# Another order of the matmul groups in a step of two attention layers of a four-layer gated transformer block

## The chip, the cores and the metric

One core of a Trainium2 chip runs the whole program in one launch. The metric is device time in microseconds (us). Durations inside the program come from one profiled execution.

## What is computed

`x` has shape (2, 1024, 256), that is 2048 rows in 16 row tiles of 128 rows; the context has shape (2, 77, 256). Four layers follow each other, each a gated cross attention on the context and a gated feed-forward part. Only two of them matter here, the attention of layer 1 and of layer 3, which have the same form (16 heads of width 16, 77 keys):

```
x = x + tanh(g_xattn[1]) * L1_xattn(layernorm(x), ctx, ctx, Wq, bq, Wk, bk, Wv, bv, We, be)
    q = (Q @ Wq + bq).reshape(B, L, H, E)      # H = 16 heads, E = 16
    k = (K @ Wk + bk) ; v = (V @ Wv + bv)      # 77 keys
    scores = einsum('blhe,bshe->bhls', q, k)
    A   = softmax(scale * scores, axis=-1)
    out = einsum('bhls,bshd->blhd', A, v)
    out = out @ We + be
```

Layer 3 is the same with its own weights. Each row tile has 16 x 77 = 1232 scores a row.

## The kernel before

The program is written engine by engine. Each engine has its own list of stages (attention 0, feed-forward 0, attention 1, and so on), and all engines meet between two stages. Inside a stage the engines are tied by semaphores: a counter is raised by the instruction that finishes something, and the reader waits for a value. Each engine runs its instructions in the order in which the code gives them, so that order is the schedule. There is no scheduler.

The attention stages of layers 1 and 3 are `att_tensor` (TensorE), `att_scalar` (ScalarE) and `att_vector` (VectorE). Each is a loop over steps t = -1 to 17; a step works on several row tiles at once, as a pipeline. `pipeline` writes the first and last steps out and puts the middle ones into a hardware loop. `has(t)` says whether row tile t exists (0 to 15), so that the first and last steps lack some parts. In step t TensorE does, before the change, in this order:

1. "xn transposes" (L336, 2 matmuls against the identity): the normalised rows of tile t+1 are turned.
2. "scores 0, 1" (L1107): query times keys of tile t. The 1232 columns are in three pieces (heads 0-5, 6-11, 12-15), each in its own PSUM bank (0, 1, 2). Query and keys are split into a high and a low part, so each piece takes three products (hi hi, lo hi, hi lo). Piece 1 is cut into 154 and 308 columns and so has six matmuls.
3. "on transposes" (L336, 2): the attention output of tile t-2, `onorm`, is turned. It waits for `on_ready`, raised by VectorE's L1280.
4. "prob transposes 0" (L336, 4), "scores 2" (L1107, 3), "prob transposes 1" (4) and "2" (2): the ten blocks of 128 probabilities of tile t-1 are turned.
5. "project" (L1131, L1132): the turned output of tile t-2 times `Wo`, plus the bias row, into bank 7.
6. "queries" (L1120): the query of tile t+1.
7. "values" (L1149): turned probabilities times values of tile t-1, ten products in the program, into bank 5 or 6.

The profile counts a 4-byte matmul of L1120, L1131 and L1149 as two rows, so that queries are x8, project is x4 and one more, and values x20.

What is turned and the queries share two PSUM banks, 3 and 4 (`TR34`), taken in turn. One filling of a bank is a unit, and a step has six: xn, on, prob 0, prob 1, prob 2, queries. ScalarE copies the first five to SBUF (`take`, L347: 0.37 us for 256 columns, 0.59 us for 512). From the sixth, ScalarE writes the high part of the query (`take_query_high`, L1197) and VectorE the low part (`take_query_low`, L1232). Each raises `tr_copied`. Before a unit is filled, TensorE waits until the unit two before it, the last in the same bank, has been copied:

```
def queries(p, unit):
    pe.wait_ge(s["tr_copied"], unit)          # the turned xn is there
    wait(pe, s["tr_copied"], tr.n - 1)        # the bank is free
```

VectorE's step: for each score piece a maximum (L1243) and a subtraction that empties the bank (L1244), `ln_apply` (L303) and `ln_stats` (L288, L290, L293) for later tiles, the gated residual of tile t-2 out of bank 7 (L1270), `take_query_low` (L1232), and at last the reciprocal and the scaling of the output of tile t-1 (L1279, L1280), which raises `on_ready`. ScalarE's step: the five copies, `take_query_high`, the exponential of tile t (L1212). In layer 3 ScalarE and GpSimd also split expert weights for the last stage (L809, L815).

Of the kernel before, what the change touches and what calls it, by code (L numbers as in the profile page):

```python
# [82 lines left out]
def has(t):  # L83

    return not isinstance(t, int) or 0 <= t < T


def wait(eng, sem, value):

    if not (isinstance(value, int) and value <= 0):  # L90
        eng.wait_ge(sem, value)
# [21 lines left out]
def flamingo(nc, x_in, ctx_t, ctx_r, gates, tables, attn_in, bias_rows, fp4_in, ffn1_in, ffn2_in, moe_in,  # L113
             v_pairs, out):
    with ExitStack() as stack:
# [57 lines left out]
        def rounded(name, base, word, shape):  # L173

            return nc.alloc_sbuf_tensor_at(name, shape, F32R, offset=base + 4 * word)
# [77 lines left out]
        def link(dve, instruction):  # L253
            instruction.then_inc(chain, 1)
            dve.wait_ge(chain, chain_n.up())

        def settle(eng, taken=vector_waits_taken):

            eng.sem_inc(taken, 1)
# [22 lines left out]
        def xt(t):  # L282
            return x[:, bass.ds(t * D, D)]
# [3 lines left out]
        def ln_stats(dve, t, slot, s, twice=False):  # L287
            link(dve, dve.bn_stats(st[:, slot, :], xt(t)))  # L288
            settle(dve)
            link(dve, dve.bn_aggr(mv[:, slot, :], st[:, slot, :]))  # L290

            mul, add = (1.0 + EPS, EPS * EPS) if twice else (1.0, EPS)
            dve.tensor_scalar(ve[:, slot:slot + 1], mv[:, slot, 1:2], mul, add, ALU.mult,  # L293
                              ALU.add).then_inc(s["stat_ready"], 1)
# [30 lines left out]
        def led(t):  # L325

            return isinstance(t, int) and t < 2
# [32 lines left out]
        qT_hi = [rounded(f"qT_hi{k}", work_at, at[0] + k * D, [P, KD, P]) for k in range(2)]  # L360
        assert at[0] + 2 * D <= 8960 - 2 * D
        xT_hi = [rounded(f"xT_hi{k}", work_at, 2 * D + k * D, [P, KD, P]) for k in range(2)]
        xT_lo = [rounded(f"xT_lo{k}", work_at, 8960 - 2 * D + k * D, [P, KD, P]) for k in range(2)]
# [720 lines left out]
        def three(a, b):  # L1084

            return (a[0], b[0]), (a[0], b[1]), (a[1], b[0])
# [7 lines left out]
        def att_tensor(pe, l):  # L1094
            s, tr = a_s[l], Count()
            no, nt, vw = len(OUT_BANKS[l]), H * WIDTH[l] // P, VW[l]
            row = {1: 0, 3: 4}[l]

            def scores(t, p, j):
                h0, h1 = SCORE_BANKS[j]  # L1100
                wait(pe, s["s_read"], 3 * t - 2 + j)
                col = (t // TB) * HK + h0 * SK
                parts = [(k, max(h0, 8 * k), min(h1, 8 * k + 8)) for k in range(KD)
                         if max(h0, 8 * k) < min(h1, 8 * k + 8)]
                for k, a, z in parts:
                    for i, (q_, key) in enumerate(three((qT_hi[p], xT_lo[p]), (kb_hi[l], kb_lo[l]))):
                        last = pe.matmul(bank[j][:, (a - h0) * SK:(z - h0) * SK], q_[:, k, :],  # L1107
                                         key[:, bass.ds(col + (a - h0) * SK, (z - a) * SK)],
                                         start=(k, a, z) == parts[0] and i == 0,
                                         stop=(k, a, z) == parts[-1] and i == 2, skip_group_check=True)  # L1110
                last.then_inc(s["s_ready"], 1)

            def queries(p, unit):

                pe.wait_ge(s["tr_copied"], unit)
                wait(pe, s["tr_copied"], tr.n - 1)
                dst = bank[TR34[tr.odd]]
                for j in range(KD):
                    for k in range(KD):
                        last = pe.matmul(dst[:, j * P:(j + 1) * P], Wq[l][:, k, j * P:(j + 1) * P], xnT[p][:, k, :],  # L1120
                                         start=j == 0 and k == 0, stop=j == KD - 1 and k == KD - 1,
                                         skip_group_check=True)
                last.then_inc(s["tr_filled"], 1)
                tr.up()

            def project(t, unit):

                pe.wait_ge(s["tr_copied"], unit)
                wait(pe, s["y_read"], t - 2)
                for k in range(nt):  # L1130
                    pe.matmul(bank[7][:, 0:D], onormT[:, k, :], Wo[l][:, k, :], start=k == 0, stop=False)  # L1131
                pe.matmul(bank[7][:, 0:D], ones3[:], brow[:, row * D:(row + 1) * D], start=False,  # L1132
                          stop=True).then_inc(s["y_ready"], 1)

            def values(t, p, units):

                v0 = ((t - 1) // TB) * KT * 3 * vw
                chunks = 0
                for g, k, a, z in value_items(l):
                    mine = [w[1] for w in value_items(l) if w[0] == g]  # L1140
                    h0, a0 = OUT_BANKS[l][g][0], tile_heads(k)[0]
                    if k == mine[0]:

                        wait(pe, s["on_ready"], no * (t - 1) + g - 1)
                    if k // 4 == chunks:
                        pe.wait_ge(s["tr_copied"], units[chunks])
                        chunks += 1
                    dst = bank[5 + (g + 1 - p) % 2][:, (a - h0) * vw:(z + 1 - h0) * vw]
                    last = pe.matmul(dst, probT[:, k, :],  # L1149
                                     Vb[l][:, bass.ds(v0 + (k * 3 + a - a0) * vw, (z - a + 1) * vw)],  # L1150
                                     start=k == mine[0], stop=k == mine[-1], skip_group_check=True)
                    if k == mine[-1]:
                        last.then_inc(s["o_ready"], 1)

            def step(t, p):
                if has(t):
                    pe.wait_ge(s["tr_copied"], tr.n)
                if has(t + 1):
                    pe.wait_ge(s["xn_ready"], t + 2)
                    transposes(pe, s, tr, [(xn[1 - p][:, k * P:(k + 1) * P], P) for k in range(KD)], TR34)  # L1160
                    xn_unit = tr.n
                if has(t):
                    scores(t, p, 0)
                    scores(t, p, 1)
                if has(t - 2):
                    pe.wait_ge(s["on_ready"], t - 1)
                    transposes(pe, s, tr, [(onorm[:, k * P:(k + 1) * P], P) for k in range(nt)], TR34)
                    on_unit = tr.n
                units = []
                for j in range(3):  # L1170
                    if has(t) and j == 1:
                        scores(t, p, 2)
                    if has(t - 1):
                        if j == 0 and isinstance(t, int) and t == 1:
                            pe.wait_ge(pads_zero, {1: 4, 3: 6}[l])
                        if j == 0:
                            pe.wait_ge(s["exp_done"], t)
                        transposes(pe, s, tr, [(prob[1 - p][:, k * P:(k + 1) * P], P) for k in range(*PT_CHUNKS[j])],
                                   TR34)
                        units.append(tr.n)  # L1180
                if has(t - 2):
                    project(t, on_unit)
                if has(t + 1):
                    queries(1 - p, xn_unit)
                if has(t - 1):
                    values(t, p, units)

            pipeline(pe, -1, step, [(tr, 2 * UNITS)], T + 1, AHEAD)
            end_stage(pe, "pe")

# [30 lines left out]
        def att_vector(dve, l):  # L1221
# [5 lines left out]
            def take_query_low(dst, hi):  # L1227
                src = bank[TR34[tr.odd]]
                tr.up()
                dve.wait_ge(s["hi_done"], his.up())  # L1230
                for j in range(KD):
                    last = dve.scalar_tensor_tensor(dst[:, j, :], src[:, j * P:(j + 1) * P], qb[l][:, j:j + 1],  # L1232
                                                    hi[:, j, :].bitcast(F32), ALU.add, ALU.subtract)
                last.then_inc(s["tr_copied"], 1)

            def step(t, p):
# [28 lines left out]
                    shift(2)  # L1265
                if has(t + ahead) and not led(t + ahead):
                    ln_stats(dve, t + ahead, (p + ahead) % 2, s)
                if has(t - 2):
                    dve.wait_ge(s["y_ready"], t - 1)
                    dve.scalar_tensor_tensor(xt(t - 2), bank[7][:, 0:D], gate, xt(t - 2), ALU.mult,  # L1270
                                             ALU.add).then_inc(s["y_read"], 1)
                if has(t + 1):
                    take_query_low(xT_lo[1 - p], qT_hi[1 - p])
                if has(t - 1):
                    for g, (h0, h1) in enumerate(OUT_BANKS[l]):
                        n = h1 - h0
# [1072 lines left out]
```

## Time and profile before

| | us |
|---|---|
| median of 3 runs | 1183.05 |
| their range | 1179.28 to 1186.84 |
| the profiled execution | 1186.84 |
| its span, first to last instruction | 1185.1 |
| TensorE busy in it | 1069.5 (90%) |
| VectorE busy | 806.2 (68%) |
| ScalarE busy | 519.9 (44%) |

The profiled execution is the slowest of the three. 1.74 us of it lie outside the span. The mean granted TensorE clock is 0.957 of full speed. The attention of layer 1 takes some 289 to 412 us from the span's start, that of layer 3 some 730 to 865 us.

### The profile page before, as it was taken

To read this page: it belongs to the slowest core of one execution; us is meant where nothing else is said; L and a number is where in the kernel's file an instruction comes from. 1 tells how busy PE (TensorE), PEld (TensorE's weight loads), DVE (VectorE), ACT (ScalarE), POOL (GpSimd) and SP (SyncE) were. 2 spreads that over 40 slices of the span, in tenths; PEclk is the share of its full clock that TensorE was granted. 3 is DMA by queue.
4 is the path that set the end of the run, shared out by engine and by line. 5 is a ranking of instruction groups with operands and counts; after the bars stand their busy time and mean duration, and the time that the engine had idled before them with its cause. 6 is when DMAs were issued, how large, how long until landed. Compare 5 with 4: busy or idle time off the path is not lost. (4 is left out here: it accounts for less than half of the span.)

```text
span 1185.1 us, 18809 instructions
## 1 busy us (share of the span) xinstructions
PE 1069.5 (90%) x6180; PEld 911.8 (77%) x6180; DVE 806.2 (68%) x1816; ACT 519.9 (44%) x1190; POOL 165.2 (14%) x224
## 2 busy tenths in 40 slices
PE   4785799998899979987999986999969999999998
PEld 3564477776899958877888865899947888888887
DVE  5687889976788645447878766888538565565454
ACT  3555544432555545444555521566524423333222
POOL 2231000000112041031000012033115000010000
PEclk9978899999899969989999999999979999999999
DMA  9301010001000000000000041000012122121221
GB/s 294 72 1 39 1 11 1 1 1 71 1 1 0 1 12 1 1 1 1 1 1 0 1 170 57 1 1 0 1 29 71 46 72 72 55 80 44 64 81 36
DMA packets 30373, 41.18 MB, mean 35 GB/s; under 512 B 13615, under 2 KB 19577, under 8 KB 29414
## 3 DMA queue, kind: packets, MB, share of 16 engines
q1 hardware_dynamic: 29437, 39.63, 10.7%
q10 hardware_dynamic: 873, 0.72, 0.3%
q8 instruction: 37, 0.61, 0.2%
q14 instruction: 26, 0.21, 0.1%
HBM read 37.80 MB, written 2.54 MB: 34 GB/s over the span
## 5 line engine op out<-in xcount | busy, mean ns | idle before, releaser
L298 POOL TENSOR_TENSOR rstd<-ve,mhalf 128x1 f32<-128x1 f32 x128 | 81.0, 633 | 780.0 <-DVE ve L293 780.0
L347 ACT COPY work<-psum 128x256 f32<-128x256 f32 (+2 forms) x256 | 105.1, 434 | 183.8 <-PE psum L336 176.4
L336 PE MATMUL psum<-ident,work 128*128 128x128 f32 (+1 forms) x656 | 111.2, 292 | 43.2 <-DVE work L303 10.0
L336 PEld LDWEIGHTS psum<-ident,work 128*128 128x128 f32 (+1 forms) x656 | 81.6, 150 | 63.8 <-issue 14.3
L2054 DVE TENSOR_TENSOR work<-psum,work 128x512 f32<-128x512 f32 x68 | 46.9, 690 | 85.1 <-ACT work L1991 85.0
L1994 ACT CAST h_hi<-work 128x512 fp32r<-128x512 f32 x68 | 42.2, 621 | 115.3 <-DVE work L2059 104.9
L1471 PE MATMUL psum<-early,work 128*128 128x352 f32 x256 | 85.1, 489 | 6.7 <-ACT zone L478 4.0
L1921 PE MATMUL psum<-x_hi,ew_hi 128*128 128x512 f32 (+1 forms) x272 | 87.3, 403 | 2.6 <-ACT work L1991 2.6
L1921 PE MATMUL psum<-x_lo,ew_hi 128*128 128x512 f32 (+1 forms) x272 | 84.5, 392 | 0.0
L1921 PE MATMUL psum<-x_hi,ew_lo 128*128 128x512 f32 (+1 forms) x272 | 84.5, 392 | 0.0
L1931 PE MATMUL psum<-ew_hi,h_hi 128*128 128x256 f32 x272 | 76.5, 281 | 5.2 <-DVE x L2074 3.8
L1471 PEld LDWEIGHTS psum<-early,work 128*128 128x128 f32 x256 | 50.6, 203 | 34.4 <-issue 5.5
L1931 PE MATMUL psum<-ew_hi,h_lo 128*128 128x256 f32 x272 | 76.3, 280 | 0.0
L1931 PE MATMUL psum<-ew_lo,h_hi 128*128 128x256 f32 x272 | 76.1, 280 | 0.0
L1149 PEld LDWEIGHTS psum<-zone,work 128*128 128x128 f32 x640 | 74.5, 193 | 0.6 <-issue 0.3
L1149 PE MATMUL psum<-zone,work 128*128 (+2 forms) x640 | 74.5, 273 | 0.0
L1991 ACT ACTIVATE work<-psum 128x512 f32<-128x512 f32 x68 | 40.7, 598 | 76.8 <-PE psum L1921 76.8
L1326 PE MATMUL psum<-zone,work 128*128 128x256 f32 (+1 forms) x320 | 71.7, 379 | 0.0
L2064 DVE TENSOR_TENSOR h_lo<-work,h_hi 128x512 fp32r<-128x512 f32 x68 | 48.6, 714 | 31.7 <-ACT h_hi L1994 31.6
L1326 PEld LDWEIGHTS psum<-zone,work 128*128 128x128 f32 x320 | 59.6, 190 | 7.4
L1371 ACT ACTIVATE work<-psum,small 128x77 f32<-128x77 f32 x256 | 62.3, 366 | 5.6 <-DVE small L1401 5.6
L1783 DVE TENSOR_TENSOR r_lo<-work,r_hi 128x512 fp32r<-128x512 f32 x32 | 28.6, 895 | 50.7 <-ACT r_hi L1732 50.7
(255 smaller groups left out, 2574.6 us busy)
## 6 DMA issues: line engine op xcount, KB each, us to landing
work<-expert_shares SPq DMA_DIRECT2D x64, 256.0 KB, 3.2
early<-in_experts_in SPq DMA_DIRECT2D x1, 6528.0 KB, 18.4
x<-in_x_in SPq DMA_DIRECT2D x4, 512.0 KB, 7.0
early<-in_W_in SPq DMA_DIRECT2D x2, 1024.0 KB, 6.0
out_x<-x SPq DMA_DIRECT2D x3, 512.0 KB, 4.5
early<-in_Wk SPq DMA_DIRECT2D x1, 1024.0 KB, 6.3
early<-in_Wq SPq DMA_DIRECT2D x1, 1024.0 KB, 8.8
zone<-in_Wv SPq DMA_DIRECT2D x1, 1024.0 KB, 13.6
```

Source lines behind the costliest of these rows:

```text
L298: pool.tensor_tensor(rstd[:, slot:slot + 1], ve[:, slot:slot + 1], mhalf[:, 0:1], ALU.pow).then_inc(s["rstd_ready"], 1)
L336: last = pe.transpose(dst[0:rows, at:at + n], src, ident[0:n, 0:n])
L347: act.copy(dst, src).then_inc(s["tr_copied"], 1)
L1149: last = pe.matmul(dst, probT[:, k, :], Vb[l][:, bass.ds(v0 + (k * 3 + a - a0) * vw, (z - a + 1) * vw)], start=k == mine[0], stop=k == min ...
L1326: pe.matmul(bank[6 + p][:, 0:D], probT2[p][:, k, :], vo[:, bass.ds(v0 + k * D, D)], start=k == 0, stop=False, skip_group_check=True)
L1371: last = act.activation(prob[p][:, h * SK:(h + 1) * SK], bank[j][:, (h - h0) * SK:(h - h0 + 1) * SK], ACT.Exp, bias=nmx[:, h:h + 1])
L1471: last = pe.matmul(bank[c][:, 0:HALF], xnT[1 - p][:, k, :], wguT[:, k, c * HALF:(c + 1) * HALF], start=k == 0, stop=k == 1)
L1921: last = pe.matmul(bank[2 * which + e % 2][:], weights(w, e, which, k), a[:, k, cols], start=n == 0, stop=n == len(passes) - 1)
L1931: last = pe.matmul(bank[6 + j // 2][:, (j % 2) * D:(j % 2 + 1) * D], h[slot(e)][:, j * P:(j + 1) * P], weights(w, e, 2), start=e == 0 and ...
L1994: act.copy(h_hi[slot(e)][:], hf[e % 2]).then_inc(s["hi_done"], 1)
L2054: ins = dve.tensor_tensor(esg[e % 2] if e < NE else hf[0], bank[2 + e % 2][:], esg[e % 2], ALU.mult)
L2064: dve.tensor_tensor(h_lo[slot(e)][:], hf[e % 2], h_hi[slot(e)][:].bitcast(F32), ALU.subtract).then_inc(s["h_ready"], 1)
```

## The change

Three moves, in both layers. On TensorE, "scores 1" is issued after the on transposes rather than before them; "queries" is issued before "project" rather than after it. On VectorE, `take_query_low` stands before the gated residual rather than after it. ScalarE's code is the same, and so are the units and their order, every semaphore and every buffer.

```
@@ att_tensor, step
                 if has(t):
                     scores(t, p, 0)
-                    scores(t, p, 1)
                 if has(t - 2):
                     pe.wait_ge(s["on_ready"], t - 1)
                     transposes(pe, s, tr, [(onorm[:, k * P:(k + 1) * P], P) for k in range(nt)], TR34)
                     on_unit = tr.n
                 units = []
                 for j in range(3):
-                    if has(t) and j == 1:
-                        scores(t, p, 2)
+                    if has(t) and j < 2:
+                        scores(t, p, j + 1)
                     if has(t - 1):
...
                         units.append(tr.n)
+                if has(t + 1):
+                    queries(1 - p, xn_unit)
                 if has(t - 2):
                     project(t, on_unit)
-                if has(t + 1):
-                    queries(1 - p, xn_unit)
                 if has(t - 1):
                     values(t, p, units)
@@ att_vector, step
+                if has(t + 1):
+                    take_query_low(xT_lo[1 - p], qT_hi[1 - p])
                 if has(t - 2):
                     dve.wait_ge(s["y_ready"], t - 1)
                     dve.scalar_tensor_tensor(xt(t - 2), bank[7][:, 0:D], gate, xt(t - 2), ALU.mult,
                                              ALU.add).then_inc(s["y_read"], 1)
-                if has(t + 1):
-                    take_query_low(xT_lo[1 - p], qT_hi[1 - p])
```

TensorE in step 2 of layer 1, before the change. `kb_hi`, `kb_lo` are the keys, `qT_hi`, `xT_lo` the query, `ident` the identity; what a row waits for stands in brackets.

```order
L1107 MATMUL psum<-kb_hi_55,xT_lo_65 128x462
L1107 MATMUL psum<-kb_hi_55,qT_hi_61 128x154 [waits att1_s_read]
L1107 MATMUL psum<-kb_lo_53,qT_hi_61 128x154
L1107 MATMUL psum<-kb_hi_55,xT_lo_65 128x154
L1107 MATMUL psum<-kb_hi_55,qT_hi_61 128x308
L1107 MATMUL psum<-kb_lo_53,qT_hi_61 128x308
L1107 MATMUL psum<-kb_hi_55,xT_lo_65 128x308
L336 MATMUL psum<-ident,work 128x128 [waits att1_tr_copied,att1_on_ready]
L336 MATMUL psum<-ident,work 128x128
L336 MATMUL psum<-ident,work 128x128 [waits att1_tr_copied,att1_exp_done]
L336 MATMUL psum<-ident,work 128x128 x3
```

The same place after the change:

```order
L1107 MATMUL psum<-kb_hi_55,xT_lo_65 128x462
L336 MATMUL psum<-ident,work 128x128 [waits att1_tr_copied,att1_on_ready]
L336 MATMUL psum<-ident,work 128x128
L1107 MATMUL psum<-kb_hi_55,qT_hi_61 128x154 [waits att1_s_read]
L1107 MATMUL psum<-kb_lo_53,qT_hi_61 128x154
L1107 MATMUL psum<-kb_hi_55,xT_lo_65 128x154
L1107 MATMUL psum<-kb_hi_55,qT_hi_61 128x308
L1107 MATMUL psum<-kb_lo_53,qT_hi_61 128x308
L1107 MATMUL psum<-kb_hi_55,xT_lo_65 128x308
L336 MATMUL psum<-ident,work 128x128 [waits att1_tr_copied,att1_exp_done]
L336 MATMUL psum<-ident,work 128x128 x3
```

The pair that waits for `on_ready` has moved up by the six matmuls of "scores 1".

TensorE at the end of the same step, before: prob transposes 1 and 2, project, queries, the first values.

```order
L336 MATMUL psum<-ident,work 128x128 [waits att1_tr_copied]
L336 MATMUL psum<-ident,work 128x128 x3
L336 MATMUL psum<-ident,work 128x128 [waits att1_tr_copied]
L336 MATMUL psum<-ident,work 128x128
L1131 MATMUL psum<-zone,work 128x256 [waits att1_tr_copied]
L1131 MATMUL psum<-zone,work 128x256
L1132 MATMUL psum<-brow,ones 128x256
L1120 MATMUL psum<-work,zone 128x128 [waits att1_tr_copied]
L1120 MATMUL psum<-work,zone 128x128 x3
L1149 MATMUL psum<-zone,work 128x34 [waits att1_tr_copied]
```

And after:

```order
L336 MATMUL psum<-ident,work 128x128 [waits att1_tr_copied]
L336 MATMUL psum<-ident,work 128x128 x3
L336 MATMUL psum<-ident,work 128x128 [waits att1_tr_copied]
L336 MATMUL psum<-ident,work 128x128
L1120 MATMUL psum<-work,zone 128x128 [waits att1_tr_copied]
L1120 MATMUL psum<-work,zone 128x128 x3
L1131 MATMUL psum<-zone,work 128x256 [waits att1_tr_copied]
L1131 MATMUL psum<-zone,work 128x256
L1132 MATMUL psum<-brow,ones 128x256
L1149 MATMUL psum<-zone,work 128x34 [waits att1_tr_copied]
```

The queries now follow the prob transposes directly; project comes between them and the values.

## Rows read from the trace of the kernel before

**Rows 1.** Stretches of the span: busy time of each engine, granted clock, DMA.

```profile
core 0: us, PE busy (x) PEld busy (x) DVE busy (x) ACT busy (x) POOL busy (x), PEclk, DMA share, GB/s
308.86:405.00 96.14, 96.14 (x764) 92.06 (x763) 76.68 (x188) 50.98 (x104) 13.64 (x20) 1.00 0.00 1
750.11:846.00 95.89, 95.89 (x762) 91.81 (x760) 76.69 (x188) 57.34 (x114) 24.27 (x21) 1.00 0.00 1
```

**Rows 2.** Waits in 750 to 846 us: who for whom, us in total, times, longest.

```profile
ACT work L347 <- PE psum L336: 21.7, 29, 1.2
ACT qT_hi L1197 <- PE psum L1120: 16.4, 13, 1.3
DVE small L1279 <- PE psum L1149: 11.5, 13, 0.9
```

**Rows 3.** Timeline of a loop step of layer 3: start, us, engine, line, operation, idle before.

```profile
764.98 0.46 PE L1107 MATMUL psum<-kb_hi,qT_hi 128*128 x1
...
772.41 0.46 PE L1107 MATMUL psum<-kb_hi,qT_hi 128*128 x1
...
772.73 0.42 DVE L1280 TENSOR_TENSOR work<-psum,small 128x256 f32<-128x256 f32 x1
...
772.92 0.19 PEld L1107 LDWEIGHTS psum<-kb_hi,qT_hi 128*128 128x128 f32 x1
...
773.12 0.23 PE L1107 MATMUL psum<-kb_hi,qT_hi 128*128 x1
...
773.75 0.72 PEld L336 LDWEIGHTS psum<-ident,work 128*128 128x128 f32 x6
773.89 0.82 PE L336 MATMUL psum<-ident,work 128*128 128x128 f32 x6
...
774.55 0.63 DVE L1243 TENSOR_REDUCE small<-psum 128x6 f32<-128x462 f32 x1
...
775.55 0.73 PEld L1131 LDWEIGHTS psum<-zone,work 128*128 128x128 f32 x4
775.61 0.86 ACT L347 COPY work<-psum 128x512 f32<-128x512 f32 x2 [0.28 <-PE psum L336]
775.65 1.03 PE L1131 MATMUL psum<-zone,work 128*128 128x256 f32 x4
...
776.63 1.05 PE L1120 MATMUL psum<-work,zone 128*128 128x128 f32 x8
```

**Rows 4.** Timeline of step 1 of layer 3, which has no project and no on transposes.

```profile
742.25 0.60 DVE L1232 SCALAR_TENSOR_TENSOR xT_lo<-psum,qb,qT_hi 128x128 fp32r<-128x128 f32 x2
742.91 0.21 PEld L336 LDWEIGHTS psum<-ident,work 128*128 128x128 f32 x2 [1.82 <-DVE xT_lo L1232]
...
745.22 0.59 ACT L347 COPY work<-psum 128x512 f32<-128x512 f32 x1 [1.46 <-PE psum L336]
...
746.09 0.86 ACT L347 COPY work<-psum 128x512 f32<-128x512 f32 x2 [0.28 <-PE psum L336]
746.78 0.97 PEld L1120 LDWEIGHTS psum<-work,zone 128*128 128x128 f32 x8 [0.72 <-ACT work L347]
746.82 1.13 PE L1120 MATMUL psum<-work,zone 128*128 128x128 f32 x8 [0.52 <-ACT work L347]
```

**Rows 5.** Timeline of the last step with scores, layer 3.

```profile
847.15 0.42 DVE L1280 TENSOR_TENSOR work<-psum,small 128x256 f32<-128x256 f32 x1
847.37 0.23 PE L1107 MATMUL psum<-kb_hi,qT_hi 128*128 128x154 f32 x1
```

**Rows 6.** Step 1 of layers 1 and 3 as stretches; columns as in rows 1.

```profile
299.41:308.86 9.45, 8.93 (x54) 8.49 (x53) 5.10 (x12) 3.56 (x7) 1.14 (x3) 0.72 0.00 0
743.11:750.11 7.00, 6.49 (x55) 6.16 (x54) 4.93 (x12) 3.62 (x8) 0.55 (x1) 1.00 0.01 2
```

More of the change, by code:

```diff
@@ L1163, in step @@
                     scores(t, p, 0)
-                    scores(t, p, 1)
                 if has(t - 2):
@@ L1170, in step @@
                 for j in range(3):
-                    if has(t) and j == 1:
-                        scores(t, p, 2)
+                    if has(t) and j < 2:
+                        scores(t, p, j + 1)
                     if has(t - 1):
@@ L1180, in step @@
                         units.append(tr.n)
+                if has(t + 1):
+                    queries(1 - p, xn_unit)
                 if has(t - 2):
                     project(t, on_unit)
-                if has(t + 1):
-                    queries(1 - p, xn_unit)
                 if has(t - 1):
@@ L1267, in step @@
                     ln_stats(dve, t + ahead, (p + ahead) % 2, s)
+                if has(t + 1):
+                    take_query_low(xT_lo[1 - p], qT_hi[1 - p])
                 if has(t - 2):
@@ L1271, in step @@
                                              ALU.add).then_inc(s["y_read"], 1)
-                if has(t + 1):
-                    take_query_low(xT_lo[1 - p], qT_hi[1 - p])
                 if has(t - 1):
```

## The prediction

> **What bounds the kernel now.** The change touches only the attention stages of layers 1 and 3, so I read those stages alone: first the stretches of their middle steps, then the waits there, then the timeline of one step.
>
> The stretches show TensorE busy in all of 96.14 and of 95.89 us at a granted clock of 1.00, its weight loads in 96%, VectorE in 80%, ScalarE in 53 to 60% [rows 1]. A matmul's end is modelled, so a full PE column alone proves little. The list of waits settles it: ScalarE and VectorE wait for TensorE [rows 2], the rest of the list is GpSimd and two short waits among those three, and TensorE is in none of its rows as the one that waits. The middle steps are TensorE's own stream, matmul after matmul, and a step takes 772.41 - 764.98 = 7.43 us [rows 3]. From this follows the rule for the sum. Reordering a full stream can gain nothing there. Every wait it puts into TensorE is paid in full. A wait can only be gained at the ends of a stage, and there TensorE's order is not changed: steps -1, 0 and 1 have no project and no on transposes, steps 16 and 17 no scores and no queries, and such a step issues the same sequence under both codes.
>
> **The change part by part: queries ahead of project.** The queries are the sixth unit of a step and go into the bank of the fourth, prob transposes 1. They may start when ScalarE has copied that one, 512 columns in 0.59 us. The copy begins at 775.61, so it ends at 776.20. Before, project stood in between: it begins at 775.65 and the queries at 776.63, 0.98 us later, with the copy long done [rows 3]. That is the cover, and the change takes it away: the queries' first weights would now load where project's load, at 775.55.
>
> The trace has this very neighbourhood. Step 1 has no project, so there the queries follow the prob transposes. The row says so: the weight load idled 0.72 us and the matmul 0.52 us for ScalarE's copy [rows 4]. The copy that begins at 746.09 ends at 746.68, and the load starts at 746.78, 0.10 us after. Carried to the loop step: 776.20 + 0.10 - 775.55 = 0.75 us. A second way, by lengths: step 1, from one scores 0 to the next, takes 7.00 us [rows 6]. A loop step without project (0.98) and without two on transposes (six loads in 0.72 us, so 0.24) would be 7.43 - 0.98 - 0.24 = 6.21 [rows 3]. The difference is 0.79 us. I take 0.76, nearer to the direct reading. From below, the matmul's own idle of 0.52 bounds it; from above 0.79 and once more the hand-over of 0.10, 0.89, because in the loop the wait value is computed in registers.
>
> It is paid where the queries have a fourth unit before them and a project was moved: steps 2 to 14, 13 a layer, 26 in all: 26 x 0.76 = 19.8 us (13.5 to 23.1). Nothing gives it back. Behind the waiting queries stand project and values, in order, on the same engine. ScalarE's query copy, VectorE's low part and the exponential come sooner relative to their readers, but nobody was waiting for them.
>
> **On transposes ahead of scores 1.** They wait for `on_ready`, raised by VectorE's L1280, which runs from 772.73 to 773.15. Before, their load came at 773.75, 0.60 us later [rows 3]; the cover was scores 1. Now they want the slot that scores 1 had: load at 772.92, matmul at 773.12. L1280 starts on the end of the previous values, as VectorE waits 0.9 us for them in each step [rows 2], so it moves neither forward nor back against TensorE. From VectorE's end to TensorE's load takes 742.91 - 742.85 = 0.06 us [rows 4]. So the load starts at 773.21, and its matmul 0.14 us after, as 773.89 follows 773.75 [rows 3], at 773.35 instead of 773.12: 0.23 us. Below, the load alone could be late without the matmul: 773.21 - 773.12 = 0.09. Above, the whole shift of the load, 0.29. In step 15 there are no xn transposes ahead of the scores: L1280 ends at 847.57, scores 1 had its matmul at 847.37 [rows 5], so 847.57 + 0.06 + 0.14 - 847.37 = 0.40 us. Steps 2 to 14 and step 15: 2 x (13 x 0.23 + 0.40) = 6.8 us; with 0.09 or 0.29 instead, and 0.26 or 0.46 in step 15, 2.9 or 8.5.
>
> Scores 1 itself now ends some 0.24 + 0.23 = 0.47 us later against the step's start. VectorE takes it up at 774.55 [rows 3], when it is through with piece 0, and the piece was ready at about the time of the on transposes' first matmul, 773.89, and a little; now it is near 774.4. It just fits. If it did not, VectorE would slip by a tenth out of over a microsecond of slack. I cost it at nothing. The split into two more changes between transposes and scores I also put at 0, at most 0.02 us each, 0.6 in all.
>
> **Low query ahead of the residual, on VectorE.** Both are there at any rate: the low part waits for ScalarE's high part, the residual for project. With project now later by 0.9 us, the old order would have held the low part behind it. The reciprocal behind both waits 0.9 us a step for the values [rows 2], and that is the cover; project reads `y_read` only a step later. Nothing either way, 0.
>
> **Sum.** 19.8 + 6.8 = 26.6, some 27 us on the profiled execution's 1186.84, so 1213.8. That execution is the slowest of three; against the median the factor is 1183.05 / 1186.84 = 0.9968, so 1210 us. By the bounds, 13.5 + 2.9 = 16 us gives 1199, and 23.1 + 8.5 + 0.6 = 32 us gives 1215. A step grows from 7.43 to about 8.42 us.
>
> **The rivals.** (a) Only the wait of the queries is real: the on transposes slip in because their load hides behind the 462-column matmul (0.09 or less). 19.8 us, 1203 us. For it: the load needs only 0.14 us and the margin is small. Against: L1280 ends after the slot.
>
> (b) The waits cost more than in step 1, as the loop's register work or VectorE's slip comes on top: 1.2 us a step, 32 us and more, 1216 us. For it: step 1 is written out, the loop is not. Against: the loop's steps show no gap from such work.
>
> (c) The clock. Step 1 of layer 1 ran at a granted clock of 0.72 of full speed, so partly at 1.2 rather than 2.4 GHz, and took 9.45 us where that of layer 3, at 1.00, took 7.00 [rows 6]. A wait of 0.8 us and one of 0.2 in each step could let the clock fall now and then: 2.45 us each time, and once in four of 26 steps 16 us more, 1226 us. Against: layer 3's step 1 holds the 0.72 us wait and stays at 1.00, as do the steps behind it [rows 1, 6]. The Trainium skill (TensorE: Matmul & The Clock Gate, "A second HAM failure mode: psum-queue depth-cycling") has it that short idle spells between matmul groups, from cycling through PSUM banks, can make the clock swing between its levels; by that rule the time is this rival's, and layer 3's step 1 does not bear it out.
>
> (d) Not slower: TensorE's stream is limited by how fast its instructions are handed over, not by the array. A wait would then let the queue fill, and what follows would run closer together and win the time back: 1183 us. It decides if the matmuls behind a wait are closer together than elsewhere. Against it: in step 1 the eight rows of the queries behind the wait take 1.13 us [rows 4], not less than the 1.05 of a loop step [rows 3], and the length of 7.00 us keeps the whole wait.
>
> **How the numbers follow.** The forecast, both waits at about the size worked out: 0.63. (a) 0.14, (b) 0.12, (c) 0.05, (d) 0.06. The time is 1210 us. The range 1199 to 1219 us takes the bounds of the two terms and one or two falls of the clock above; it leaves out (d) and most of (c). Within 1% of 1183 (1171 to 1195; about what a measurement of this kernel tells from no change) lies (d) and a little of (a) with low bounds: 0.06. Faster by more needs a wait of TensorE to vanish, and there is none in the middle steps: 0.02. Slower by over 1%: 0.92.
>
> **What would show it.** In the waits of the changed kernel: TensorE's L1120 for ScalarE's L347, 28 times or so at 0.5 to 0.8 us, and L336 for VectorE's L1280, about 28 times at 0.1 to 0.3 us. In the timeline a loop step of 8.4 us with a clock of 1.00, VectorE's L1279 still waiting for the values. A block of queries under 1.05 us or a loop step back at 7.43 would speak for (d), a clock under 1.00 in the middle stretches for (c), and no wait at L1120 would make the whole prediction wrong.

## The result, and the profile after

The changed kernel takes 1202.11 us (1200.91 to 1206.84) against 1184.94 of the kernel before, measured beside it. The ratio is 1.0158, with a 95% interval of 1.0126 to 1.0192: 1.6% slower. (The ratio and its interval are worked out from the single runs. On 1184.94 us it stands for 18.7 us; the two medians alone differ by 17.2.) The forecast was 1210 us in a range of 1199 to 1219, so the direction and the range held, and the rise came out 8 to 9 us too large (26.6 us forecast).

First the stretches of the middle steps after the change: from the scores of step 2 to those of step 15, for layers 1 and 3 (13 steps each), and then one loop step. Columns are stretch, length, busy time of each engine, granted clock, DMA.

```profile
304.02:411.84 107.82, 101.85 (x768) 91.29 (x767) 76.34 (x188) 51.21 (x104) 13.62 (x20) 1.00 0.00 1
755.78:863.74 107.96, 101.97 (x768) 91.43 (x767) 76.36 (x188) 58.38 (x114) 24.20 (x21) 1.00 0.00 1
797.46:805.75 8.29, 7.86 (x61) 7.04 (x61) 6.00 (x15) 4.66 (x9) 1.83 (x2) 1.00 0.00 0
```

Thirteen steps took 96.55 us before (the stretch is shown below, for the second run of the kernel before). Now they take 107.8 to 108.0, that is 8.30 us each instead of 7.43. TensorE, which was busy in all of such a stretch [rows 1], is now idle in some 6 us of it by the modelled ends. Its clock stays at 1.00. VectorE's and ScalarE's busy times are those of before: the work is the same, the step is longer.

The waits in the middle steps of layer 3 after the change, from 757 to 862 us (who for whom, us in total, times, longest):

```profile
DVE small L1278 <- PE psum L1149: 17.7, 12, 1.5
ACT qT_hi L1196 <- PE psum L1120: 13.0, 13, 1.0
PEld psum L1120 <- ACT work L347: 8.9, 13, 0.7
DVE xT_lo L1231 <- ACT qT_hi L1196: 6.7, 13, 1.6
PE psum L1120 <- ACT work L347: 6.0, 13, 0.5
PEld psum L336 <- DVE work L1279: 3.8, 12, 0.3
```

In the list of before TensorE waited for nobody. Here it waits in each step, twice. The queries' first weight load idles 8.9 / 13 = 0.68 us for ScalarE's copy, and the on transposes' load 3.8 / 12 = 0.3 us for VectorE's scaling (L1279 is the L1280 of before, since VectorE's lines moved by one). VectorE's own wait for the values grew from 0.9 us [rows 2] to 1.5: it is not what bounds.

The same two places in the timeline of one loop step:

```profile
797.46 0.46 PE L1107 MATMUL psum<-kb_hi,qT_hi 128*128 x1
...
797.78 0.42 DVE L1279 TENSOR_TENSOR work<-psum,small 128x256 f32<-128x256 f32 x1
797.96 0.37 PE L1107 MATMUL psum<-kb_hi,xT_lo 128*128 x1
798.25 0.20 PEld L336 LDWEIGHTS psum<-ident,work 128*128 128x128 f32 x2 [0.31 <-DVE work L1279]
798.26 0.44 PE L336 MATMUL psum<-ident,work 128*128 128x128 f32 x2
...
798.44 0.19 PEld L1107 LDWEIGHTS psum<-kb_hi,qT_hi 128*128 128x128 f32 x1
798.45 0.33 PE L1107 MATMUL psum<-kb_hi,qT_hi 128*128 x1
...
799.31 0.60 PE L336 MATMUL psum<-ident,work 128*128 128x128 f32 x4
...
799.59 0.63 DVE L1242 TENSOR_REDUCE small<-psum 128x6 f32<-128x462 f32 x1
...
800.81 0.86 ACT L347 COPY work<-psum 128x512 f32<-128x512 f32 x2 [0.28 <-PE psum L336]
...
801.45 0.97 PEld L1120 LDWEIGHTS psum<-work,zone 128*128 128x128 f32 x8 [0.67 <-ACT work L347]
801.45 1.16 PE L1120 MATMUL psum<-work,zone 128*128 128x128 f32 x8 [0.43 <-ACT work L347]
...
805.75 0.46 PE L1107 MATMUL psum<-kb_hi,qT_hi 128*128 x1
```

Scaling ends at 798.20 and the transposes' load starts at 798.25. The copy of prob transposes 1 ends at 800.81 + 0.59 = 801.40 and the queries' load starts at 801.45. Before, the queries came 0.98 us after project's start with the copy long done [rows 3]. Scores piece 1, late by the first wait, still reaches VectorE in time: L1242 takes it up 799.59 - 797.46 = 2.13 us into the step, as before (774.55 - 772.41 = 2.14).

**Where the rest went.** The steps alone make 2 x 11.3 = 22.6 us, and yet the profiled executions differ by only 1200.2 - 1185.1 = 15.1 us. The stretches outside the two attention stages say where. After:

```profile
0.00:282.33 282.33, 230.90 (x1003) 171.02 (x1004) 224.00 (x434) 131.48 (x290) 34.76 (x57) 0.95 0.16 44
427.84:734.32 306.48, 276.80 (x1557) 238.26 (x1558) 203.95 (x518) 146.28 (x450) 53.94 (x84) 0.96 0.06 24
878.24:1200.18 321.94, 304.38 (x1725) 260.80 (x1725) 182.03 (x380) 107.96 (x183) 30.46 (x27) 0.98 0.19 60
```

And the same three of the first profile of the kernel before:

```profile
0.00:286.05 286.05, 234.76 (x1003) 174.80 (x1004) 224.17 (x434) 131.39 (x290) 34.76 (x57) 0.93 0.16 44
421.06:728.63 307.57, 277.60 (x1557) 238.65 (x1558) 205.27 (x519) 146.33 (x450) 54.79 (x84) 0.96 0.06 23
862.34:1185.05 322.71, 304.86 (x1725) 261.04 (x1725) 181.80 (x379) 107.94 (x183) 30.19 (x27) 0.98 0.19 60
```

Code that nobody touched took 910.7 us after and 916.3 before, 5.6 us less, most of it in the first stretch, where the granted clock was 0.95 instead of 0.93. The rest is at the two ends of the attention stages: step 1 of layer 1 took 8.47 us instead of 9.45 [rows 6], at a clock of 0.80 instead of 0.72, and the end of layer 3, shown below, took 1.2 us less, that of layer 1 0.3 us more. Whether the 5.6 us belong to the change or to the run is a question for the experiments.

### The profile page after: what moved, and what is told of

Same layout as the page of the kernel before. It is cut to its first block and busy times, and to the rows that moved or that the text cites. A ratio compares the mean times of both kernels' runs of the same rounds, so it can differ in the third digit from the quotient of the medians.

```text
span 1200.2 us, 18809 instructions
## 1 busy us (share of the span) xinstructions
PE 1073.1 (89%) x6180; PEld 902.8 (75%) x6180; DVE 804.3 (67%) x1816; ACT 520.6 (43%) x1190; POOL 164.5 (14%) x224
## 5 line engine op out<-in xcount | busy, mean ns | idle before, releaser
L336 PE MATMUL psum<-ident,work 128*128 128x128 f32 (+1 forms) x656 | 117.0, 293 | 43.1 <-DVE work L303 10.4
L1242 DVE TENSOR_REDUCE small<-psum 128x6 f32<-128x462 f32 (+1 forms) x96 | 55.6, 579 | 9.8 <-PE psum L1107 9.7
## 6 DMA issues: line engine op xcount, KB each, us to landing
early<-in_experts_in SPq DMA_DIRECT2D x1, 6528.0 KB, 18.5
```

The costliest lines, as they stand in the source:

```text
L336: last = pe.transpose(dst[0:rows, at:at + n], src, ident[0:n, 0:n])
L1242: link(dve, dve.tensor_reduce(mx[:, h0:h1], sc, AX_X, ALU.max))
```

## The experiments

All variants are variants of the kernel before or of the changed one, and each is read first by its 13 middle steps of layer 3, because these repeat to 0.1 us from profile to profile, where whole runs scatter by several.

**The kernel before, once more.** No edit.

> The kernel before, once more, for the spread of the stages that the change does not touch. Step account: middle steps 7.43 to 7.45 us again. If the some 6 us by which the result stays under the sum of the steps is the clock's run-to-run luck in other stages, this run's time of the stages outside the two attentions differs from the first profile by some microseconds and its low-clock time with it; if the change itself makes the other stages shorter, they come out within 1 us of the first profile.

Measured: 1179.62 us, ratio 1.0015 (0.9994 to 1.0037). Steps 2 to 14 of layer 3:

```profile
741.33:837.88 96.55, 96.55 (x767) 92.46 (x767) 76.72 (x188) 57.78 (x114) 24.28 (x21) 1.00 0.00 1
```

7.43 us a step, as before. Outside the two attention stages it took 910.0 us, against 916.3 in the first profile of the same program. All eleven profiles other than that first one lie between 908.9 and 913.2, whatever was changed, the changed kernel's two at 910.8 and 912.9. So the 5.6 us are the scatter of a run, and the first profile of the kernel before was the outlier.

**Queries ahead of project, alone.**

```
+                if has(t + 1):
+                    queries(1 - p, xn_unit)
                 if has(t - 2):
                     project(t, on_unit)
-                if has(t + 1):
-                    queries(1 - p, xn_unit)
```

> Only queries ahead of project; scores 1 and VectorE as before. Theory (each wait is paid in full): middle steps 7.43 + 0.68 to 0.72 = 8.11 to 8.15 us, 26 steps, +18 us, 1203 us; TensorE's L1120 waits for ScalarE's L347 28 times at 0.65 to 0.75, L336 never for VectorE's scaling. Rival (the two waits share slack): a step here grows by the whole 0.86 or by under 0.5.

Measured: 1197.1 us, ratio 1.0149 (1.0113 to 1.0186), +17.6 us by the ratio and +18.5 by the medians. The 13 steps, one loop step, and TensorE's waits from 756 to 850 us:

```profile
753.43:859.24 105.81, 99.83 (x767) 92.80 (x767) 76.37 (x188) 58.37 (x114) 24.27 (x21) 1.00 0.00 1
786.05:794.16 8.11, 7.69 (x61) 7.14 (x61) 6.00 (x15) 4.66 (x9) 2.90 (x4) 1.00 0.00 0
```

```profile
PEld psum L1120 <- ACT work L347: 8.2, 12, 0.7
PE psum L1120 <- ACT work L347: 5.5, 12, 0.5
```

105.81 / 13 = 8.14, so this move costs 0.71 us a step and 26 x 0.71 = 18.5 us. TensorE waits for ScalarE's copy and, in that list, for nothing else.

**On transposes ahead of scores 1, alone.**

```
                     scores(t, p, 0)
-                    scores(t, p, 1)
...
-                    if has(t) and j == 1:
-                        scores(t, p, 2)
+                    if has(t) and j < 2:
+                        scores(t, p, j + 1)
```

> Only the on transposes ahead of scores 1; the rest as before. Theory: middle steps 7.43 + 0.14 to 0.18 = 7.57 to 7.61 us, some +4.5 us, 1189 us; L336 waits for VectorE's scaling 28 times, 0.3 us at the weight load. Rival (the weights hide behind the 462-column matmul): 7.43 us, nothing.

Measured: 1180.89 us, ratio 1.0017 (0.9999 to 1.0034), 2 us, less than the 4.5 expected; but the other stages scatter by as much. The steps are clear:

```profile
745.43:844.13 98.70, 98.70 (x767) 91.05 (x767) 77.05 (x188) 57.79 (x114) 24.14 (x21) 1.00 0.00 1
```

98.70 / 13 = 7.59: 0.16 us a step, 4.3 us in all. Note the PE column: all of the stretch is "busy" although each step holds a wait, as the list of waits over these 13 steps shows:

```profile
PEld psum L336 <- DVE work L1279: 4.1, 13, 0.3
```

The modelled end of the last 462-column matmul of scores 0 lies behind the start of the transposes and so covers the gap (in the timeline above 797.96 + 0.37 = 798.33, the transposes start at 798.26); the wait shows only in the weight loads (91.05 instead of 92.46). The two moves add up: 0.71 + 0.16 = 0.87, and the full change costs 8.30 - 7.43 = 0.87.

**The queries in a bank that is free.** The values of a step write one of banks 5 and 6; the other was emptied by VectorE at the step's start, before the on transposes. Queries there need not wait for the copy of prob transposes 1. Nothing else is taken away: the semaphores that order the old readers of that bank are waited for anyway.

```
 def queries(p, unit):
     pe.wait_ge(s["tr_copied"], unit)
-    wait(pe, s["tr_copied"], tr.n - 1)
-    dst = bank[TR34[tr.odd]]
+    dst = bank[6 - p]
...
-def take_query_high(dst):
-    src = bank[TR34[tr.odd]]
+def take_query_high(dst, p):
+    src = bank[6 - p]
```

`take_query_low` reads from the same bank, by the same edit.

This was put on the full change, on "queries ahead of project" alone, and on the kernel before.

> The full change, but the queries are written to the bank of 5 and 6 that the values do not use in this step, so that they need not wait for ScalarE's copy of prob transposes 1. Theory: the wait at L1120 goes, middle steps 7.43 + 0.14 to 0.18 = 7.57 to 7.61 us, and step 1 falls from 7.00 to some 6.25; 1187 us. Rival (the copy of xn or TensorE's own hand-over holds the queries, not the bank): middle steps stay at 8.29.

Measured: 1181.77 us, ratio 1.0016 (0.9995 to 1.0036), against 1.0158 and 1.0180 for the same order with the shared bank. The 13 steps, and step 1:

```profile
743.47:842.11 98.64, 98.64 (x768) 90.94 (x767) 75.38 (x188) 58.35 (x114) 24.17 (x21) 1.00 0.00 1
737.19:743.47 6.28, 6.28 (x54) 6.16 (x54) 4.84 (x13) 3.69 (x8) 0.55 (x1) 1.00 0.01 3
```

Steps are at 7.59, exactly those of the on transposes alone: the whole 0.71 is gone. The expected 1187 us stood on the 1184.94 of the first measurement; on the 1178.64 of the kernel before measured beside this variant it is 1181.

> The kernel before with queries ahead of project, and the queries in the free bank. Theory (only the bank made them wait): middle steps fall from 8.14 back to 7.43 to 7.45 us, the whole 0.71, and the time is that of the kernel before. Rival (part of the 0.71 is the order itself: the change from transposes to queries, weights before project): a remainder of 0.05 us a step or more.

Measured: 1179.22 us, ratio 0.9997 (0.9977 to 1.0017):

```profile
740.44:837.00 96.56, 96.56 (x768) 92.47 (x767) 75.99 (x188) 58.38 (x114) 24.28 (x21) 1.00 0.00 1
```

Queries ahead of project cost nothing at all if the bank is free, so here the order by itself has no price, and neither has the neighbourhood of transposes and queries.

> The kernel before in its own order, with the queries in the free bank of 5 and 6. Theory: middle steps 7.43 as before (nothing waits there), step 1 some 0.7 us shorter in each layer (6.28 in layer 3 instead of 7.00), so 1.4 us in all, 0.1%, too little for the ratio to show and at the edge of what the other stages scatter by. Rival (another bank disturbs VectorE's reads there): middle steps above 7.45.

Measured: 1178.49 us, ratio 0.9999 (0.9982 to 1.0015); steps 7.43, and step 1 is 6.28 us instead of 7.00 [rows 6]. The small wait that the kernel before has at step 1 is won, but the run time can't show 1.4 us.

**VectorE's move, undone and alone.**

> Both moves on TensorE, VectorE in the order of before (residual, then low query). Theory (VectorE's move is worth nothing): middle steps 8.29 to 8.33 as with the full change, VectorE's reciprocal still waits for the values, but less than 1.47 us; same time as the full change within 2 us. Rival: the low query, now held behind the late project, reaches the next step's start and the step grows by 0.1 us or more.

Measured: 1201.85 us, ratio 1.0191 (1.0154 to 1.0229). The stretch is 107.91 us, 8.30 a step, that of the full change. VectorE now waits for project instead, and a little less for the values:

```profile
DVE small L1278 <- PE psum L1149: 14.1, 13, 1.2
...
DVE x L1269 <- PE psum L1132: 11.7, 13, 1.8
```

> Only VectorE's move. Theory: middle steps 7.43 us, nothing; the low query now waits for ScalarE's high part for some 0.2 us and the reciprocal behind waits that much less. Rival: the step changes by 0.05 us or more.

Measured: 1177.73 us, ratio 0.9982 (0.9963 to 1.0001), and 96.55 us for the 13 steps, the same hundredth as before. The reciprocal's wait falls from 0.9 to 6.4 / 13 = 0.5 us, and the low query waits instead, 7.5 / 12 = 0.6 us for ScalarE's high part, where 0.2 was expected. VectorE's order is worth nothing in either setting.

**A larger wait of the same kind.** The kernel before, with the on transposes ahead of scores 0 as well.

```
+                if has(t - 2):
+                    pe.wait_ge(s["on_ready"], t - 1)
+                    transposes(pe, s, tr, [(onorm[:, k * P:(k + 1) * P], P) for k in range(nt)], TR34)
+                    on_unit = tr.n
                 if has(t):
                     scores(t, p, 0)
                     scores(t, p, 1)
-                if has(t - 2):
...
```

> The kernel before, with the on transposes ahead of scores 0 too, so that they want VectorE's result 0.54 us sooner than in the change. Theory (the wait is what is missing until VectorE's scaling is done and handed over, paid in full): weight load idle of some 0.85 us, middle steps 7.43 + 0.75 to 0.83 = 8.18 to 8.26 us, +20 us; the clock stays at 1.00. Rival of the clock: an idle spell of 0.8 us in each step lets the clock fall in the middle steps, single steps over 9 us.

Measured: 1215.91 us, ratio 1.0300 (1.0267 to 1.0333), the slowest of all. The 13 steps of layer 3, then two neighbouring steps:

```profile
760.62:874.37 113.75, 106.18 (x767) 98.46 (x766) 76.71 (x188) 57.42 (x113) 24.16 (x21) 0.94 0.00 1
777.12:785.41 8.29, 7.73 (x61) 7.14 (x60) 6.00 (x15) 4.60 (x9) 0.99 (x2) 1.00 0.00 0
785.41:795.28 9.87, 9.31 (x61) 8.59 (x60) 6.16 (x15) 4.60 (x9) 1.81 (x2) 0.83 0.01 2
```

and the place where TensorE waits, at the border between the two:

```profile
784.18 0.41 PE L336 MATMUL psum<-ident,work 128*128 128x128 f32 x2
...
785.16 0.20 PEld L336 LDWEIGHTS psum<-ident,work 128*128 128x128 f32 x2 [0.80 <-DVE work L1280]
785.16 0.47 PE L336 MATMUL psum<-ident,work 128*128 128x128 f32 x2 [0.56 <-DVE work L1280]
785.40 0.29 PEld L1107 LDWEIGHTS psum<-kb_hi,qT_hi 128*128 128x128 f32 x1
785.41 0.75 PE L1107 MATMUL psum<-kb_hi,qT_hi 128*128 x1
```

A step at full clock grew by 8.29 - 7.43 = 0.86 us, a little over the 0.75 to 0.83 expected. That is 22.4 us for 26 steps. The same wait stands ahead of the scores of step 2, so step 1 is longer too (7.99 us in layer 3 instead of 7.00), some 2 us for both layers. And six of the 26 steps took 9.7 to 9.9 us: their granted clock was 0.83 or 0.84, so partly at 1.2 instead of 2.4 GHz. The first scores matmul behind the wait lasts 0.75 us there, against 0.46 at full clock [rows 3]. These falls make 6 x 1.5 = 9 us. Together that is 33 us; the medians differ by 34.2. The theory had the wait right and the clock, which it expected to stay at 1.00, wrong; the rival of the clock was right.

**The changed kernel, once more.** No edit.

> The changed kernel once more, on one chip with the runs of before. By the steps (26 x 0.87 and 0.3 us at the end of each stage) it must be 23.2 us slower, a ratio of 1.0197. If the ratio of 1.0158 was the chip's and the clock's scatter, this one lies at 1.017 to 1.021; if the change also shortens something outside the two stages, it stays at 1.013 to 1.017 and the profile shows the other stages some 5 us shorter than those of the kernel before in this call.

Measured: 1201.82 us, ratio 1.0180 (1.0152 to 1.0207), +21.3 us by the ratio and +20.1 by the medians. Its 13 steps are 107.88 us, against 107.96 in its first profile. The interval holds the 1.0197 of the step account, and the outside stages took 912.9 us. What is left of the gap has a place, the end of the stage. From the scores of step 15 to the end of layer 3, in the first profile of the kernel before:

```profile
846.65:862.34 15.69, 13.61 (x91) 12.09 (x90) 7.33 (x18) 5.26 (x10) 0.28 (x1) 0.85 0.01 1
```

And after the change:

```profile
863.74:878.24 14.50, 12.30 (x91) 10.52 (x90) 7.18 (x18) 5.24 (x10) 0.03 (x1) 1.00 0.00 1
```

All three profiles with steps of 7.43 us and the shared bank have 15.69 there. Queries ahead of project alone, at full clock, has 14.19, the full change 14.50 and 14.51, also at full clock. So step 15 costs 0.3 us more, as the third part of the sum had it (0.40), and layer 3 gets 1.5 us back because the longer stage happens not to meet a stretch of low clock at its end. That it is the clock is read off the two rows; why it falls in the one case was not tried, and it does not follow from the order alone: with VectorE's move undone the same end took 14.76 us at 0.95. At the end of layer 1 there is no such pattern: 15.66 and 14.19 us in the two profiles of the kernel before, 16.00 and 14.76 in the two of the changed one.

## Why the prediction was right, and what was off

- **TensorE's stream bounds the middle steps, and each wait put into it is paid in full.** Right: what a wait costs is not won back behind it. 0.71 and 0.16 us were measured separately and 0.87 together, in stretches of 13 steps that repeat to 0.1 us, and taking the cause of one wait away gives its whole price back. But the price is not the idle time that the list shows at the weight load: 0.67 us of it cost 0.71 a step, 0.31 us cost 0.16.
- **Queries: 0.76 us a step from step 1 of the same kernel.** Right in place and cause, as the free bank shows; measured 0.71, so 18.5 us instead of 19.8. The hand-over from copy to load was read in step 1, 0.10 us. In the loop it is 0.05. Steps 2, 3, 12 and 13, written out on both sides of the loop, keep the hand-over of 0.11 and take 8.33 to 8.34 us, against 8.29 in most of the loop's steps. The forecast feared the opposite, that the loop's register work would come on top.
- **On transposes: 0.23 us.** Mis-sized: 0.16 measured. The load's start was right (0.06 after VectorE's end forecast, 0.05 measured). Two steps failed, in opposite directions. The first is "its matmul 0.14 us after": in the flowing stream of the kernel before the load leads its matmul by that much, but behind this wait the two rows start together (798.25 and 798.26); rows 4 had it already, 746.78 and 746.82. So the matmul starts 798.26 - 797.46 = 0.80 us into the step where the slot was at 0.71 [rows 3], and is only 0.09 late. The second is the change between groups, put at 0.02 us each at most. Scores 1, from its first matmul to that of the next group, took 773.89 - 773.12 = 0.77 us [rows 3] and takes 799.31 - 798.45 = 0.86 behind the transposes, while the two transposes before it take 0.19 us where they took 0.22 in the trace of before. The difference is the remaining 0.07. One thing goes with it: the first weights of scores 1 used to be loaded 0.20 us ahead of their matmul (772.92 and 773.12), now 0.01 (798.44 and 798.45); that this is the cause was not tried. With step 15, 26 x 0.16 + 2 x 0.3 = 4.8 us instead of 6.8. That the term came so near is in part luck.
- **VectorE's move is free, and scores 1 still fit.** Right: 7.43 with it alone, 8.30 without it in the full change.
- **The sum.** 18.5 + 4.8 = 23.3 us instead of 26.6, a ratio of 1.0197. The first measurement gave 1.0158 with an interval that ends at 1.0192, the second 1.0180 with one that holds it. But for step 15, the forecast took the ends of the stages as unchanged. They are so in order, but not in clock: 1.5 us come back at the end of layer 3, which makes 21.8 us, 1.0184, inside both intervals. That is an account after the fact, as the clock at layer 1's end scatters without a pattern. What the first measurement still lacks, 17.2 us (18.7 by the ratio) against 21.8, is of the size of the scatter that unchanged stages showed (908.9 to 916.3 us). It lies with the kernel before: the changed kernel had 1202.11 and 1201.82 us, the kernel before 1184.94 in the first measurement and 1178.64 to 1181.72 in the three later ones.
- **The rivals.** (a), only the queries wait, had 1203 us, nearer to the measured 1202.11 than the forecast's 1210, so the time alone would have picked it. The steps decide: with the queries' wait alone they would be 8.14 us, and they are 8.30; the on transposes cost 0.16, not 0.09 or less. It was right that the on transposes' matmul would be late by only 0.09. (b), 1.2 us a step, is out: a step grew by 0.87, and the loop's steps are the shorter ones. (d) is out: 8.29 us, and the queries' block behind the wait takes 1.16 us, not under 1.05. (c), the clock, does not happen in the changed kernel, whose middle steps all run at 1.00, and does in the variant with one wait of 0.80 us next to the step's border, at 0.83 or 0.84 in six of 26 steps. The Trainium skill (TensorE: Matmul & The Clock Gate, "A second HAM failure mode: psum-queue depth-cycling") has it that short idle spells between matmul groups can make the clock swing between its levels; the trace of that variant agrees, those of the changed kernel's middle steps do not show it. The total of idle alone does not explain it, since the full change loses 0.87 us a step without a fall and this variant 0.86 with six. What does (one spell instead of two, or that only two short transposes stand ahead of it) was not tried and stays open.

## What to carry to other kernels

On an engine whose stream is full, ask of every group what it waits for and which neighbour covered that wait; moving the neighbour away costs what it covered, once a step. Here the larger price could be read before the run in a first step of the same pipeline, where the neighbour is missing anyway: 0.76 us from step 1, 0.71 measured. Where two groups share a buffer, look for a free one: with the queries in the idle bank the same reordering cost nothing.

Compare steps, not runs, when an effect is near a per cent: 13 equal steps repeat to 0.1 us, the runs of the kernel before spread over 6 to 9.

## What was not expected of the hardware

- A wait can sit in a stretch whose PE column says 100%: 98.70 of 98.70 us with 13 waits, 4.1 us in all, at the weight loads. The PEld column (91.05 us instead of 92.46) and the list of waits show it.
- After a wait in the loop the first weight load and its matmul start within 0.01 us of each other, where in the flowing stream the load leads by 0.11 to 0.14 (0.04 after the wait in the written-out step 1).
- Two idle spells of 0.68 and 0.3 us a step left the clock at full, with one of 0.80 us behind two transposes it came down in six of 26 steps, at 1.4 to 1.6 us each.
- The untouched stages of one program differed by some 6 us between two executions (916.3 and 910.0), with the mean clock of the whole span at 0.957 and 0.962.
